# A fused macaron block on 8 cores: three q-row copies put on ScalarE, mask building behind the first norm, and every engine's order new

## The edit

Of the chunk 0 copies of the q rows, that of head group 0 stays on VectorE and those of groups 1 to 3 go to ScalarE, under a semaphore of their own (`q_copied`). GpSimd builds the masks after the first two reciprocal roots instead of before them, and waits for the four scalings of the first norm first. The model of the times is given earlier weight arrivals, another split of the branch's price, and the new copies. The orders of TensorE, ScalarE, VectorE and GpSimd are all new lists; at the head TensorE sums the flag (FS) before the last of the seven begun products instead of behind it. The lists are cut to their first lines here.

```diff
-X_LANDS = (3900.0, 4900.0)
+X_LANDS = (3700.0, 4600.0)
...
 ORDER = {
     "tensor": (
-        "WU*2 XT*2 WU XT*2 WU G*2 U*2 G*2 U FS BR U G U XT G U D*2 XT D*6 G D*4 G U*2 G U G XT*2 G QK G U*3 "
-        "RR*2 D*2 MX*3 MXK*3 MX D*3 MX MXK MX*3 MXK*3 D*4 MX*2 MXK MX*2 MXK*3 D*3 RR V RR V MXK MX*4 MXK*4 "
-        "RR*2 XT*2 MT RR*2 S MX SK S SK S MXK MX SK MXK MX MXK MX MXK QK S MX MXK MX MXK S SK MX SK MX MXK MX "
-        "MXK S SK MX MXK S SK MXK MX*3 MXK*3 S SK V MT MX S MX SK MX MXK MX MXK MX MXK*3 V MX*2 S MX MXK*2 S "
...
+        "WU*2 XT*2 WU XT*2 WU G U G*2 U*2 FS G BR U G U XT G XT U D*12 G U G U G*2 XT*2 G U QK G U*3 RR*2 D*2 "
+        "MX*4 MXK*4 D*3 MX*4 MXK*4 D*3 RR D*3 RR*2 D RR MX MXK MX*3 MXK*2 MX MXK V MXK MX*3 MXK*2 MX MXK*2 V "
+        "XT RR MT XT RR S MX MXK MX SK MXK MX MXK MX MXK MX MXK QK S MX*2 SK MXK S MX*2 MXK SK MXK S*2 SK MX "
+        "SK MXK*2 MX S*2 SK MX MXK*2 SK MX S SK MXK MT V MX*3 MXK MX S MXK*2 MX SK MXK MX MXK*2 V MX S MX SK "
...
     "scalar": (
-        "LA XC HW XC*3 HW*5 SI HW SI*2 HH SI HH HW HH HW HH SI XC SI XC HH*2 SI*3 HH*2 XC*2 SI Q0 SI Q2 SI "
-        "HH*3 RW HH VC RW VC RW XC*2 MC RW EX*7 Q0 EX Q2 VC EX MC VC EX*10 O EX MC EX*10 O EX*4 MC EX*7 O EX "
...
+        "LA XC*2 HW XC*2 HW*6 SI*3 HH SI HH SI HH XC HH SI HW HH HW HH XC SI*3 HH SI XC*2 HH*2 Q0 SI Q2 SI RW "
+        "HH*3 RW*3 VC RW VC XC MC XC RW EX RW EX*7 Q0 MC Q2 VC EX VC EX*7 O EX MC EX*9 O EX*2 MC EX*12 O EX "
...
     "vector": (
-        "WM ST*2 AG ST*2 NO AG NO XW NO*2 XL XW XL*3 XW*7 FA FR ST*2 AG ST*2 NO AG NO HM NO*2 HM*3 ID HM XL "
-        "HM XL FOLD RE*2 ST*3 AG ST HM AG NO HM NO*3 HM Q1 HM*2 RW HM MR*9 RE*2 ST*3 AG MR ST MR AG NO RW "
-        "NO*2 MR NO MR*4 RW*2 MR*10 Q1 MR*23 RC MR ON MR*10 RC MR*2 ON MR MB MR*8 RC MR ON MB MR*9 RC MR*2 ON "
...
+        "WM ST*2 AG ST*2 AG NO*4 XW XL*4 XW*8 FA FR ST*2 AG ST NO ST AG HM NO*3 HM*2 ID HM*2 XL HM FOLD XL "
+        "RE*2 ST*3 AG ST HM AG NO*4 HM*2 Q1 HM*2 RW HM MR*8 RE ST*2 RE AG MR*4 NO ST*2 AG NO MR NO*2 MR*16 Q1 "
+        "MR*26 RC MR ON MR*5 RC MR ON MR*3 MB MR*8 RC MR*2 ON MR*3 MB MR*3 RC MR ON MR*5 MB MR*2 WR MR ST*2 "
...
     "gpsimd": (
-        "TR RS*4 HL*6 FILL RS*2 PK HL LOW HL Q3 HL*4 RS*2 MP*2 Q3 MP*5 RS MP RS MP*3 HL*3 RS MP HL*6 RS HL*3"
+        "RS*2 TR RS*2 HL*6 FILL RS*2 HL*2 PK Q3 HL*4 LOW RS MP RS MP Q3 MP*5 RS*2 MP*3 HL MP HL*2 RS MP HL*4 "
+        "RS HL*5"
     ),
...
@@ -345,7 +346,7 @@
                 ("RE", norm - 2, i // PAIR, 0) if norm < 4 else ("WR", norm - 4, i // PAIR)]
 
     issued, landed = 740.0, [*X_LANDS] + [
-        7300.0 + 900.0 * n for n in range(len(FETCH) - 2)]
+        6800.0 + 850.0 * n for n in range(len(FETCH) - 2)]
...
-    add("vector", ("FR",), 120, after=[("FS",)], frees=[(("FS",), None)])
-    add("tensor", ("BR",), 1100 + 0.25 * sum(PREFIX) * (1.68 * CHUNK + 58), after=[("FR",)] +
+    add("vector", ("FR",), 120, after=[("FS",)], frees=[(("FS",), None)], lag=850.0)
+    add("tensor", ("BR",), 350 + 0.25 * sum(PREFIX) * (1.68 * CHUNK + 58), after=[("FR",)] +
...
-    add("gpsimd", ("TR",), 4000)
+    add("gpsimd", ("TR",), 4000, after=[("NO", 0, TPC - 1)])
...
-                    add("scalar" if of_k else "vector", ("RW", g, of_k), 480 if of_k else 610,
+                    add("scalar" if of_k or g else "vector", ("RW", g, of_k), 480 if of_k or g else 610,
                         after=[("RR", g, 1)], frees=[(("RR", g, of_k), None)])
...
-        picks_set, rows_picked, q_placed, k_placed = sems("picks_set", "rows_picked", "q_placed", "k_placed")
+        picks_set, rows_picked, q_placed, q_copied, k_placed = sems(
+            "picks_set", "rows_picked", "q_placed", "q_copied", "k_placed")
...
-                return (k_placed if k[1] else q_placed), k[0] + 1
+                return (k_placed, k[0] + 1) if k[1] else (q_copied, k[0]) if k[0] else (q_placed, 1)
...
                 elif kind == "TR":
 
+                    pool.wait_ge(xn_done, TPC)
                     r = slice(0, ROWS)
                     nc.gpsimd.memset(steps[r, :, :, :], 0.0).then_inc(masks_cleared, 1)
...
                 elif kind == "RW":
 
-                    g, _ = k
-                    act.wait_ge(rows_picked, 2 * g + 2)
+                    g, of_k = k
+                    act.wait_ge(rows_picked, 2 * g + of_k + 1)
+                    if not of_k:
+                        nc.scalar.copy(q_rows[:, 0, g, :], bank(("RR", g, 0))).then_inc(q_copied, 1)
+                        continue
                     if g == 0:
                         act.wait_ge(pads_summed, 1)
                     nc.scalar.activation(k_rows[:, 0, g, :], bank(("RR", g, 1)), ACT.Identity,
...
                 elif kind == "RW":
-                    g, _ = k
-                    if g == 0:
-                        dve.wait_ge(picks_set, PICKS)
-                        nc.vector.tensor_reduce(pads[:, HPG * HD3:], pads[:, 0:HPG * HD3], AX_X, ALU.add).then_inc(pads_summed, 1)
-                    dve.wait_ge(rows_picked, 2 * g + 1)
-                    nc.vector.tensor_copy(q_rows[:, 0, g, :], bank(("RR", g, 0))).then_inc(q_placed, 1)
+                    dve.wait_ge(picks_set, PICKS)
+                    nc.vector.tensor_reduce(pads[:, HPG * HD3:], pads[:, 0:HPG * HD3], AX_X, ALU.add).then_inc(pads_summed, 1)
+                    dve.wait_ge(rows_picked, 1)
+                    nc.vector.tensor_copy(q_rows[:, 0, 0, :], bank(("RR", 0, 0))).then_inc(q_placed, 1)
...
                             pe.wait_ge(rows_loaded[1][a % NG], LOADED)
                         else:
-                            pe.wait_ge(q_placed, a % NG + 1)
+                            pe.wait_ge(*((q_copied, a % NG) if a % NG else (q_placed, 1)))
                             pe.wait_ge(k_placed, a % NG + 1)
```

## The computation

```python
x = x + 0.5 * ffn(layernorm(x), w_gate, w_up, w_down)
x = x + attn(layernorm(x), wq, wk, wv, wo, head_dirs, scale)
x = x + 0.5 * ffn(layernorm(x), w_gate, w_up, w_down)

def ffn(x, w_gate, w_up, w_down):      # integer weights times 1/127, 768 hidden
    return (silu(x @ wg.T) * (x @ wu.T)) @ wd.T

def attn(x, ...):                      # 16 heads; q and k have 3 numbers per head, v has 16
    q3, k3, v = heads(x @ wq), heads(x @ wk), heads(x @ wv)
    scores = (q3 @ k3.T) * scale + (q3 @ dirs)[..., :, None] * (k3 @ dirs)[..., None, :]
    return softmax(where(causal, scores, -inf)) @ v @ wo
```

## Where the time went without the edit

| | before |
|---|---|
| time, median of 3 runs | 207.78 us (207.54 to 207.94) |
| the profiled execution: time, span | 207.9 us, 205.9 us |
| busy PE / PEld | 198.0 / 134.9 us |
| busy DVE / ACT / POOL | 167.3 / 138.0 / 61.5 us |
| granted TensorE clock, all cores | 1.0 of full speed (one at 0.999) |
| chain of waits by engine | PE 86%, DVE 6%, DMA 3%, issue 2%, ACT 1% |

### Its profile

One profiled execution on the slowest core, in us unless ns is written; L12 is line 12 of the kernel. 1 busy time (PEld: TensorE's weight loads), 2 busy tenths in 40 slices (PEclk: granted clock), 3 DMA queues, 4 the chain that ended last, 5 costly groups with the idle time before them and its releaser, 6 DMA issues.

```text
span 205.9 us, 6317 instructions; the slowest of 8 cores (205.1 to 205.9 us)
## 1 busy us (share of the span) xinstructions
PE 198.0 (96%) x2453; PEld 134.9 (66%) x2453; DVE 167.3 (81%) x397; ACT 138.0 (67%) x292; POOL 61.5 (30%) x128
## 2 busy tenths in 40 slices
PE   7897999999999999999999999999999999999993
PEld 2465898668756856446566466555566467779992
DVE  3796988358999999999999999999989881226772
ACT  2354942581258769888858979777798977872850
POOL 7503885796140411011010311001041421225400
PEclk9999999999999999999999999999999999999999
DMA  5876000000000432200000000000000000000212
GB/s 150 265 253 181 3 2 0 2 5 0 0 3 3 120 89 87 90 4 0 3 0 3 5 5 0 3 0 3 3 0 3 0 6 3 0 3 0 76 57 80
DMA packets 6342, 7.78 MB, mean 38 GB/s; under 512 B 1768, under 2 KB 3912, under 8 KB 6312
## 3 DMA queue, kind: packets, MB, share of 16 engines
q1 hardware_dynamic: 6312, 7.35, 11.6%
HBM read 5.10 MB, written 2.04 MB: 35 GB/s over the span
## 4 chain that ended last, share of the span: by engine, by line
PE 86%; DVE 6%; DMA 3%; issue 2%; ACT 1%; SPq 0%; DVEq 0%
PE banks L1221 26%; PE banks L1431 17%; PE banks L1385 13%; PE banks L1334 12%; PE banks L1253 5%; PE banks L1442 4%; DVE maxima L1171 4%; DMA w_f<-w_gate 3%; PE banks L1300 2%; PE banks L1408 2%; PE banks L1357 1%; PE banks L1416 1%; PE banks L1396 1%; PE banks L1399 1%; DVE x_lo L1112 1%
## 5 line engine op out<-in xcount | busy, mean ns | idle before, releaser
L1014 ACT ACTIVATE probs<-banks 128x512 f32<-128x512 f32 (+1 forms) x160 | 79.6, 566 | 15.9 <-PE banks L1253 8.3
L1171 DVE TENSOR_REDUCE maxima<-banks 128x1 f32<-128x512 f32 (+3 forms) x128 | 67.2, 578 | 2.5 <-PE banks L1253 1.3
L1221 PE MATMUL banks<-x_hi,w_hi 128*128 128x512 f32 (+1 forms) x120 | 41.5, 367 | 0.5 <-DVE x_lo L1112 0.5
L1221 PE MATMUL banks<-x_lo,w_hi 128*128 128x512 f32 (+1 forms) x120 | 39.3, 349 | 1.3 <-issue 1.3
L1431 PE MATMUL banks<-probs,v_aug 128*32 128x256 f32 (+3 forms) x576 | 38.6, 385 | 0.1
L1385 PE MATMUL banks<-k_rows,q_rows 30*128 30x512 bf16 (+3 forms) x192 | 35.5, 327 | 0.0
L896 POOL TENSOR_TENSOR h_lo<-h_sb,h_hi 128x512 fp32r<-128x512 f32 (+1 forms) x24 | 27.3, 1153 | 22.3 <-ACT h_hi L971 22.1
L1385 PE MATMUL banks<-q_rows,k_rows 30*128 30x256 bf16 (+3 forms) x288 | 33.4, 272 | 0.2
L1171 DVE TENSOR_REDUCE maxima_own<-banks 128x1 f32<-128x256 f32 (+2 forms) x64 | 27.1, 477 | 1.4 <-PE banks L1253 1.0
L1253 PE MATMUL banks<-edges,steps 32*128 32x32 bf16 (+1 forms) x704 | 27.9, 180 | 0.0
L963 ACT ACTIVATE act_sb<-banks 128x512 f32<-128x512 f32 (+1 forms) x30 | 15.1, 514 | 16.7 <-PE banks L1221 16.2
(11 more groups left out here) (98 smaller groups left out, 258.8 us busy)
## 6 DMA issues: line engine op xcount, KB each, us to landing
x<-x_in SPq DMA_DIRECT2D x4, 256.0 KB, 6.1
rows_dram<-qk_parts SPq DMA_DIRECT2D x6, 144.0 KB, 2.4
w_f<-w_gate SPq DMA_DIRECT2D x3, 256.0 KB, 6.7
w_f<-w_up SPq DMA_DIRECT2D x3, 256.0 KB, 6.9
w_f<-w_down SPq DMA_DIRECT2D x3, 256.0 KB, 7.9
out<-x SPq DMA_DIRECT2D x3, 256.0 KB, 2.6
q_rows<-rows_dram SPq DMA_DIRECT2D x4, 128.0 KB
k_rows<-rows_dram SPq DMA_DIRECT2D x4, 128.0 KB
```

The source lines that it names most:

```text
L1014: nc.scalar.activation(probs[:, unit % PROBS, j, 0:n], bank(("S", a, u, j))[:, 0:n], ACT.Exp).then_inc(exp_done, 1)
L1171: last = nc.vector.tensor_reduce(to, bank(("MX", a, u, j))[:, o:o + n], AX_X, ALU.max)
L1221: op = nc.tensor.matmul(to, stationary, moving, start=(first and k == 0), stop=(last and k == len(ops) - 1))
```

## Timing with the edit

Change in run time: +1.5%.

The changed kernel took 211.15 us (median of 6 executions, 209.84 to 211.49) against 207.69 us (207.54 to 207.94) for the kernel before: a ratio of 1.0153, 95% interval 1.0133 to 1.0173. It is 3.5 us slower.

What follows compares the result with a forecast made beforehand. The prediction took VectorE as nearly full in the attention stage and TensorE alone as setting the end behind 160 us. It summed 207.8 - 0.8 - 0.3 to 206.7 us, 206.8 with new-order losses; range 205.5 to 208.3 us.

Steps and rivals of the forecast that it cites:

- the adding should cost nothing: Attention stage, 50 to 60 us: three q copies of about 0.69 us each fit ScalarE's 7.7 us to spare, costing nothing.
- I count half of them, about 0.8 us, as reaching the end: Attention stage: three q copies leaving VectorE free 2.0 us there, of which about 0.8 us shortens the kernel.
- The head gives 0.3 us: Kernel start: one begun product behind the flag's sum hides sum and flag, 0.14 + 0.17 us; the 1.14 us branch stays.
- nothing counted: Kernel start: masks leave the first reciprocal root's way, but second token pair and weights arrive later anyway; no gain counted.
- with a little lost in new orders: All engines' new lists: a small loss, raising the forecast from 206.7 to 206.8 us.
- The strongest way to the other side: Groups 1 to 3: ScalarE's consecutive q and k copies delay first maxima 0.7 us each; 208.6 us; chance of slower 0.19.

## Afterwards

### Why the prediction was wrong

I forecast 206.8 us with 205.5 to 208.3 us, faster with a chance of 0.62. Measured were 211.15 us against 207.69 us, slower by 1.5%.

**The main cause** is the rest of the new orders, that is, everything but the head and the copies. With the head of the change alone in the old order the kernel took 206.89 us, with the copies alone in the old order 207.94 us: neither makes it slower. On cores whose clock did not fall (mean granted clock of 0.997 or more) the spans are 205.3 us before, 204.0 us with the head alone, 205.6 us with the copies alone and 207.55 us with the change. So the remaining orders cost 207.55 - 204.0 - 0.3 = 3.25 us there, if the head and the copies are worth in the new orders what they are worth in the old. The copies are not: with all the new orders but the copies left on VectorE the span was 208.55 us, so that the orders by themselves cost 208.55 - 204.0 = 4.55 us, and the copies gave 1.0 us of it back. The orders cost something on each side of 63 us, where the second q and k product starts: new order in front of it only, 206.5 us; new order behind it only, 207.1 us (one execution, three cores). The head and the copies, each as measured alone, would give 204.3 us. Behind it, TensorE is left with 72 instead of 60 down products of the last feed-forward past 180 us, worth 1.4 us by estimate at 0.12 us each. In front of it, one place is measured alone: GpSimd builds the pick matrix behind two other steps, and moving it ahead brought the kernel from 211.15 to 209.86 us and the span from 207.55 to 206.4 us.

**The second cause** is TensorE's clock. On some cores it fell to half (in the profiled execution for 3.4 us from 68.6 us on), and such a core ended with a mean granted clock of 0.993 or less; call that a fall. In the changed kernel 8 of 48 cores had one, in the kernel before 2 of 192. The two rows of each fence are the same stretches of the same execution, first on core 4, then on core 5; the sixth figure behind the length is the clock.

```profile
66.00:69.00 3.00, 3.00 (x75) 2.19 (x70) 2.85 (x6) 2.89 (x7) 1.00 (x4) 1.00 0.02 5
69.00:72.00 3.00, 3.00 (x51) 2.42 (x49) 2.75 (x8) 2.54 (x6) 0.71 (x1) 1.00 0.38 98
```

```profile
66.00:69.00 3.00, 3.00 (x73) 2.05 (x67) 2.83 (x6) 2.87 (x7) 1.00 (x4) 0.93 0.02 5
69.00:72.00 3.00, 3.00 (x11) 2.53 (x10) 2.24 (x6) 1.89 (x4) 0.69 (x1) 0.50 0.37 98
```

Both cores do the same work at nearly the same times until 68.6 us; then one gets half the clock (0.50, 1.2 GHz) and issues 11 products where the other issues 51. Its span is 209.2 against 207.8 us. The Trainium skill says, in "TensorE: Matmul & The Clock Gate", Part 1, that the clock is set by how busy TensorE has recently been, and its table of states has 1.2 and 2.4 GHz. By the levels the trace agrees (0.50 and 1.00); the busy column reads 3.00 of 3.00 us ahead of the fall on both cores, and so does not tell them apart. What TensorE did there was score products, which use 30 or 32 of 128 rows: alone for 2.9 us (65.7 to 68.6 us) in the changed kernel. Over the kernels measured, falls and the length of that stretch in the profiled execution go together: 2.5 us in the kernel before (2 of 192 cores) and with the head alone (1 of 72), 2.9 us with the change (8 of 48), 3.4 us with the new order in front of 63 us only (10 of 24). But when a product with v was put in between, so that no such stretch was longer than 2.05 us, 9 of 16 cores fell all the same, in the profiled execution near 73 us. So the falls come with the new orders; that score products alone bring them is argued, not shown. Why only some cores of an execution fall was not tested. Four of the six executions had falls and took 210.92 to 211.49 us (median 211.4), two had none and took 209.84 and 210.54 us (mean 210.2). So an execution with falls took about 1.2 us more. Of the 3.5 us between the medians about 1.0 us hang on the falls, and 2.5 us (210.2 against 207.7 us) on the orders without them.

Step by step:

- *"the adding should cost nothing", since ScalarE has room for the three copies.* Right as far as the times tell: with the copies alone 207.94 us, within the interval of no change, though the spans grew by 0.3 us.
- *Of the 2.0 us taken off VectorE, "I count half of them, about 0.8 us, as reaching the end".* Half of 2.0 us is 1.0, not 0.8. In the old order the step was wrong: with the copies alone VectorE's busy time from 50 to 80 us fell from 29.43 to 27.43 us and the time did not fall. In the new order, the one that the forecast was about, the same copies were worth 1.0 us of span (208.55 to 207.55 us) and 0.9 us of time (212.02 to 211.15 us). So the size came out, but by luck: the prediction worked out no order in which half would reach the end, and nothing in its reasons tells the two orders apart. The Trainium skill says in "Perfetto Trace Analysis", Identifying the Most-Contended Engine, that the engine of highest occupancy is to be optimised first, with TensorE judged by its weight loads. By that VectorE comes first in this stretch (29.43 of 30 us against 20.44 us of weight loads); in the old order work taken off it gave nothing, and the measurement decides.
- *The head gives 0.3 us, from the sum and the flag alone.* Right in sign, mis-sized: 1.3 us of span, 0.8 us of time. At the branch itself the gain was 0.21 us, near the 0.3 us. The failing term is the start of the norm: I wrote that the masks leave the way of the first reciprocal root, "nothing counted". On core 3 of the kernel before VectorE sat idle for 1.10 us until the first reciprocal root and scaled its first tokens at 6.90 us; with the head alone it did so at 6.00 us. There VectorE also no longer checks a piece of the weights (0.68 us) between the scalings. Together the first feed-forward product began at 9.96 instead of 11.33 us; the two were not tested apart.
- *"with a little lost in new orders", 0.1 us.* This is the step that failed worst. The new orders were most of the diff's lines, I had no row for them, and I took them as neutral; they cost 3.25 us of span, or 4.55 us with the copies counted apart.
- *The strongest way to the other side: q and k copies in a row make the first maxima late, 208.6 us.* Not this way as stated: in the old order a q copy and a k copy in a row moved the last k copy by 0.4 us and the span by 0.3 us. But the k rows of the last group were late all the same, by 4.5 us with the new order in front of 63 us. 1.9 us of it are there from the first group on, and ScalarE's list has an exponential and its table load between the last two copies; what that lateness cost was not measured by itself. In all, the range was too narrow above: its top stood on one small mechanism, while the order of every engine was new.

What stays open: which steps of the new order behind 63 us leave the 12 products for the end; how much of the cost in front of it, beyond the late pick matrix, is the late k rows; why the copies are worth 1.0 us in one order and nothing in the other; and what lets the clock fall. Only the halves and the pick matrix were tested.

### What to carry to other kernels

A busy share near 100% says that an engine has little idle time, not that the time ends with it. What it is worth to take work off it depends on the order: the same 2.0 us gave nothing in one order and 1.0 us in another, so measure it in the order that it will run in. When a diff carries new orders for all engines beside a small edit, the orders are the change: test the edit and the orders apart. And look at the granted clock of every core, not of one: a new order can bring falls of the clock on some cores only, and one edit that was meant to end them moved them instead.

### What the runs showed of the hardware

- With the head of the change alone, TensorE was 1.6 us ahead behind the branch on core 3 (16.34 against 17.93 us), and the spans were 1.3 us shorter by their medians (204.0 against 205.3 us): most of a lead gained in the first 17 us reached the end, through nearly 190 us of engines working by fixed lists.
- The flag's branch cost TensorE 1.41 us of idle time where nothing stood behind the sum, and 0.34 us where one begun product did; but there it also had 0.56 us of idle time ahead of the sum, and the net gain was 0.2 us.
- The falls of the clock came on single cores and cost such a core of the changed kernel 1.9 us of span (209.45 against 207.55 us, medians); an edit that put 1.9 us of full-width work ahead of 68.5 us moved the falls from near 69 to near 73 us and did not end them (9 of 16 cores).
- The same three copies on ScalarE were worth 1.0 us of span in the new order (207.55 against 208.55 us) and nothing in the old one.
